# The causal mask of the diagonal pieces: from four products on TensorE to the operation on VectorE that takes the maximum

### Which function is being tuned?

```python
# _L2_attn_ref, H = 16 heads, D = 8, L = 1024
q, k, v = (to_heads(q), to_heads(k), to_heads(v))
scores = jnp.einsum('bhqd,bhkd->bhqk', q, k) * scale
scores = scores + alibi_bias(H, L)[None]      # -inf where key > query
attn = jax.nn.softmax(scores, axis=-1)
ctx = jnp.einsum('bhqk,bhkd->bhqd', attn, v)
```

### Which lines change?

The pieces on the diagonal are no longer masked by PE. GpSimd lays a mask of 512 columns in SBUF once (384 of zeros, then the 128 of the triangle), and DVE adds its last `keys` columns to the scores in the operation that takes the maximum. This operation takes one head at a time, reads the scores in PSUM and the mask in SBUF, writes the sums back to where the scores were, and gives one column of maxima. Pieces off the diagonal, the masks of the scores with keys on the partitions, and the order of the work stay as they were.

```diff
+        piece_mask = work[:, 6 * ARR:6 * ARR + CH]
+
+        def on_diagonal(a, m):
+            _, _, _, qt, pc, _ = a.pieces[m]
+            return a.causal and (pc + 1) * CH >= P * (qt + 1)
...
@@ def attention_products / piece(m), PE
-                diag = a.causal and (pc + 1) * CH >= P * (qt + 1)
                 at = a.duo(unit, duo)
                 for half in range(HALVES):
                     rows = slice(HALF * half, HALF * half + a.max_row)
                     last = pe.matmul(ps[:, 2 * a.buffer[use] + half, 0:keys],
                                      q_stack(a, qt // a.otiles)[rows, at, qt % a.otiles * P:(qt % a.otiles + 1) * P],
-                                     ks[rows, at, pc * CH:pc * CH + keys], start=True, stop=not diag)
-                if diag:
-                    last = both_masked(a.buffer[use], keys - P, 1)
+                                     ks[rows, at, pc * CH:pc * CH + keys], start=True, stop=True)
                 last.then_inc(s(n + "_mxmm"), 1)
...
@@ def maxima / piece(m), DVE
-                dve.tensor_reduce(columns[:, i % 2, :, duo, qt % a.otiles, pc], ps[:, buffer:buffer + 2, 0:keys], AX.X, ALU.max
-                                  ).then_inc(s(n + "_mx"), 1)
+                if on_diagonal(a, m):
+                    for half in range(HALVES):
+                        x = ps[:, buffer + half, 0:keys]
+                        last = dve.tensor_tensor_reduce(x, x, piece_mask[:, CH - keys:], 1.0, LOWEST, ALU.add, ALU.max,
+                                                        columns[:, i % 2, half, duo, qt % a.otiles, pc:pc + 1])
+                else:
+                    last = dve.tensor_reduce(columns[:, i % 2, :, duo, qt % a.otiles, pc], ps[:, buffer:buffer + 2, 0:keys], AX.X, ALU.max)
+                last.then_inc(s(n + "_mx"), 1)
...
@@ maxima, before the first piece, DVE
+            if a.causal:
+                dve.wait_ge(s("piece_mask"), 2)
...
@@ GpSimd, after the normalisation ahead of the attention
+            pool.wait_ge(s("ld_const"), 64)
+            pool.memset(piece_mask[:, 0:CH - P], 0.0).then_inc(s("piece_mask"), 1)
+            pool.tensor_copy(piece_mask[:, CH - P:], mask16[:, 1, 0, :]).then_inc(s("piece_mask"), 1)
             split_maxima(pool, A2)
```

### Where does the old version spend its time?

One profiled execution on the slowest core, in us unless ns is written; L12 is line 12 of the kernel. 1 busy time (PEld: TensorE's weight loads), 2 busy tenths in 40 slices (PEclk: granted clock), 3 DMA queues, 4 the chain that ended last, 5 costly groups with the idle time before them and its releaser, 6 DMA issues.

```text
span 598.4 us, 9441 instructions; the slowest of 8 cores (581.2 to 598.4 us)
## 1 busy us (share of the span) xinstructions
PE 511.9 (86%) x3754; PEld 267.8 (45%) x3754; DVE 383.9 (64%) x779; ACT 245.2 (41%) x369; POOL 57.3 (10%) x100
## 2 busy tenths in 40 slices
PE   3938877899976999999998899999967678999986
PEld 2437554585554444333434654444336222333334
DVE  3897865754546886778530465546589398999603
ACT  2621343220030454666675222222224206888862
POOL 1021111110100000000000100000014000110100
PEclk9958999878776686889989789999998777999998
DMA  8400006606048700000001528100005737000000
GB/s 236 125 1 0 2 1 153 216 8 138 1 135 186 103 2 4 2 2 4 4 1 41 186 41 172 36 0 0 1 18 169 178 74 108 3 3 2 2 2 10
DMA packets 23922, 35.42 MB, mean 59 GB/s; under 512 B 2862, under 2 KB 16886, under 8 KB 23598
## 3 DMA queue, kind: packets, MB, share of 16 engines
q1 hardware_dynamic: 23590, 34.36, 23.7%
q10 hardware_dynamic: 288, 0.46, 0.2%
HBM read 27.39 MB, written 7.27 MB: 58 GB/s over the span
## 4 chain that ended last, share of the span: by engine, by line
PE 54%; DVE 21%; issue 9%; ACT 6%; DMA 6%; POOL 2%; SPq 2%; POOLq 0%; ACTq 0%; DVEq 0%
PE ps L695 10%; DVE mcol L1299 5%; PE ps L677 5%; PE ps L943 5%; PE ps L952 5%; PE ps L652 5%; PE ps L954 5%; ACT work L1108 4%; DMA ks<-kd 3%; PE ps L902 3%; PE ps L707 2%; DVE stats L1360 2%; PE ps L594 2%; DVE xn L1371 2%; PE ps L636 2%
## 5 line engine op out<-in xcount | busy, mean ns | idle before, releaser
L1299 DVE TENSOR_REDUCE mcol<-ps 128x2 f32<-128x1024 f32 (+3 forms) x160 | 165.0, 1062 | 46.2 <-PE ps L636 24.6
L1108 ACT ACTIVATE work<-ps 128x1024 f32<-128x1024 f32 (+3 forms) x160 | 141.7, 899 | 76.0 <-PE ps L636 39.8
L695 PE MATMUL ps<-work 128*32 128x256 f32 (+2 forms) x1216 | 95.3, 389 | 4.6 <-ACT xn L1090 4.1
L652 PE MATMUL ps<-ks,qs 48*128 48x512 bf16 (+4 forms) x320 | 63.7, 401 | 12.2 <-DMA ks<-kd 4.7
L677 PE MATMUL ps<-qs,ks 51*128 51x256 bf16 (+2 forms) x448 | 61.1, 317 | 3.7 <-DMA qs<-mpart 1.7
L594 PE MATMUL ps<-ident 128*128 128x128 f32 x374 | 52.6, 307 | 0.5 <-ACT work L1079 0.5
L594 PEld LDWEIGHTS ps<-ident 128*128 128x128 f32 x374 | 51.6, 223 | 2.7 <-issue 2.7
L1780 POOL TENSOR_TENSOR rstd<-var,mhalf 128x4 f32<-128x4 f32 (+1 forms) x21 | 21.7, 1033 | 258.9 <-DVE var L1366 218.2
L677 PEld LDWEIGHTS ps<-qs,ks 51*128 51x128 bf16 (+1 forms) x448 | 16.9, 95 | 65.5 <-issue 43.9
L1646 DVE TENSOR_TENSOR work<-work,ps 128x512 f32<-128x512 f32 x32 | 22.0, 688 | 32.6 <-PE ps L954 29.3
L1243 ACT ACTIVATE work<-ps 128x512 f32<-128x512 f32 x32 | 18.9, 598 | 58.4 <-PE ps L952 58.4
(11 more groups left out here) (257 smaller groups left out, 635.0 us busy)
## 6 DMA issues: line engine op xcount, KB each, us to landing
work<-gates SPq DMA_DIRECT2D x22, 256.0 KB, 10.0
work<-in_vpad SPq DMA_DIRECT2D x2, 2048.0 KB, 12.2
w<-in_w SPq DMA_DIRECT2D x1, 3072.0 KB, 21.1
kd<-work SPq DMA_DIRECT2D x6, 384.0 KB, 3.3
ks<-kd SPq DMA_DIRECT2D x12, 192.0 KB, 5.7
ks<-kd SPq DMA_DIRECT2D x6, 384.0 KB, 8.6
kd<-work SPq DMA_DIRECT2D x6, 256.0 KB, 3.4
work<-in_wmod SPq DMA_DIRECT2D x1, 1152.0 KB
```

Source lines behind the costliest of these rows:

```text
L652: last = pe.matmul(ps[:, 2 * a.buffer[use] + half, 0:keys], q_stack(a, qt // a.otiles)[rows, at, qt % a.otiles * P:(qt % a.otiles + 1) * P ...
L695: last = pe.matmul(ps[row:row + STRIP, AV_BANK, lo:hi], v[:, unit // a.maps, kt + j, sl], pslots[:, k % PSLOTS, sl % HALVES, j * a.qwidth ...
L1108: act.activation(pslots[:, k % PSLOTS, :, f:CH], ps[:, buffer:buffer + 2, f:CH], ACT.Exp).then_inc(s(n + "_exp"), 1)
L1299: dve.tensor_reduce(columns[:, i % 2, :, duo, qt % a.otiles, pc], ps[:, buffer:buffer + 2, 0:keys], AX.X, ALU.max).then_inc(s(n + "_mx"), 1)
```

### What were the times without the change?

| | |
|---|---|
| time, median of 3 runs | 604.38 us (603.92 to 605.33) |
| the profiled execution, its own time | 600.24 us |
| its span, slowest core (5) | 598.4 us |
| spans of the cores | 581.2 to 598.4 us |
| PE busy | 511.9 us (86%) |
| PEld busy (weight loads, beside PE) | 267.8 us (45%) |
| DVE busy | 383.9 us (64%) |
| ACT busy | 245.2 us (41%) |
| POOL busy | 57.3 us (10%) |

### Faster or slower?

The edit cost 1.3% of the run time.

The kernel became slower: the ratio to the kernel before is 1.0126, with a 95% interval of 1.0076 to 1.0175, that is 7.6 us more (4.6 to 10.6) of 604, where 4 us less had been forecast. The medians of all 14 runs of each are 604.0 and 605.6 us; the ratio leaves out the executions in which one die was held back by a lower granted clock, among them the two that were profiled, before and after. The one after took 604.0 us, its span is 602.1 us in core 5.

What follows compares the result with a forecast made beforehand. PE was taken to pace the causal attention, DVE close behind, tied by three PSUM buffers. Steps 6 us less, beginning about 1.6 us more: net 4 to 5 us less, forecast 600.5 us, range 595 to 609; 0.58 for faster.

Steps and rivals of the forecast that it cites:

- What the new operation costs on DVE: Masked pieces on DVE: two operations over 512 instead of one maximum over 1024, 0.2 us more each, about 10 us for 50.
- The beginning gets later: Ahead of the steps, where DVE sets the pace: the first eight maxima add about 1.6 us, delaying all that follows.
- PE sets the pace: Causal attention steps: PE, with DVE close behind, bounds the 95 us stretch; without the products it needs about 89, 6 less.
- A lower granted clock may take a part back: With PE less busy, a lower granted clock may take back part of the gain; no size was given.

### Why was the prediction wrong?

The change made the kernel 1.26% slower (ratio 1.0076 to 1.0175), 7.6 us, where 4 us less was forecast. The main cause is the clock of TensorE. The steps of the causal attention (the scores computed again, their exponential, the product with the values) run beside most of the pieces; without the mask products among them, a core was granted half of the full clock (0.50) for 18.6 us of the steps instead of 7.8 us (mean of eight cores). By the stretch that took 17.9 us at full clock and 20.9 us with 6.8 us at 0.50, every us at the low clock cost 0.44 us, some 4.8 us in all, the largest term. The next is the new operation on DVE, 3.3 us; what the removal of the products gave at full clock was 2.1 us.

That the clock falls more often without the products is shown by intervention. With the products put back on PE, although DVE masked too, the low time was 4.9 us and the ratio 1.0057; put back only on the 50 pieces beside the steps, 7.1 us and 1.006. In every kernel without them it was 12.9 to 21.5 us, also where DVE took the plain maximum as before the change and no mask was added at all (15.7 us). The 4.8 us are an estimate from this low time, of one traced execution a kernel; the measured ratios with and without the products overlap in their intervals, and with the products put back on the first 14 pieces only the low time was 14.5 us but the ratio 1.0033 (0.9966 to 1.0100).

- **What the new operation costs on DVE: right.** The forecast took 0.2 us more for each masked piece (there are 64, of 128 queries and two heads each), by the time of a plain addition. The first eight pieces, which DVE alone paces, took 7.29 us instead of 5.95: 0.17 us each. A head of 512 elements took 0.65 us from start to start, about half of the 1252 ns that a TENSOR_TENSOR_SCAN over 512 took the earlier trace rows.
- **The beginning gets later: right in kind, a little small.** Forecast 1.6 us; up to the third set's maxima 2.2 us. Without the fused operation it was 0.0.
- **"PE sets the pace", so that the steps need 6 us less: this step failed.** The forecast took 50 pieces at 0.31 us off PE's 95 us and let the longer of two engine loads, plus some waiting, set the stretch. It read PE's load (19.9 of 20 us) in core 5, which was granted 0.81 there; at full clock PE was busy 19.5 of 20.5 us. At full clock the steps became 1.0 us shorter in all (a set, one of the eight parts of the attention, 20.5 to 20.2 us): the removal alone gave 2.1 us, measured with no mask on either engine, and the fused operation took 1.1 us back. PE's busy time was no measure of what could be gained: 20.1 us of mask products went, and PE's whole busy time fell from 511.9 to 509.1 us. Fills by PE and reads by DVE and ACT go through three shared buffers in turn, and relieving one engine shortens the round by a fraction. It holds for DVE too: 3.9 us a set taken off DVE, by letting it read half of the pieces off the diagonal, shortened a set by 0.9 us. That the buffers are what ties the engines is argued from this; no kernel with a fourth buffer was tried.
- **"A lower granted clock may take a part back": the direction was right, the size failed.** It was left out of the sum, with no number, and was the largest term. In core 1 the clock had stood at full for the whole of the steps before the change; after it, it fell three times, at 212, 294 and 314 us. The profile gave a sign of this ahead of time: in core 5 of the kernel before, the clock was 0.81 in a stretch where PE was busy 99% of the time, so a busy PE was no proof of a full clock. In the 6.8 us ahead of the second fall PE paused for 1.1 us at most. The longest pause at the same place before the change, where the clock held, was 1.1 us too, so the traces show no pause as the cause.

Against the forecast, the term of the steps was off by 5.0 us, that of the clock by 4.8 us and that of the beginning by 0.6 us. With all of them put right the sum is 2.2 - 1.0 + 4.8 = 6.0 us slower, inside the measured 4.6 to 10.6. What stays open is how the chip decides on a fall. PE's busy time ahead of one (5.34 of 6.8 us, 79 products) hardly differs from that at the same place before the change (5.47 us, 96 products), where the clock held. And falls differ from core to core of one kernel: before the change six of eight had at least one in the steps.

### What carries over to other kernels?

Work taken off an engine that is 95% busy (PE here, 19.5 of 20.5 us at full clock) is worth its time only if the engine sets the pace; where engines pass a few buffers around, take a fifth to a quarter of it until a run says more (here 0.5 of 2.5 us of products on PE and 0.9 of 3.9 us on DVE, for each set), and try which engine's relief comes through (here a lighter read by DVE on top of the change gave 0.9939 of the time before, where the change alone gave 1.0110 on the same chip). On PE, products that look like waste may be what keeps the clock up (here the low time was 4.9 to 7.8 us with them beside the steps and 12.9 to 21.5 us without): before removing them, look at the granted clock of every core in that stretch, and price a fall (here 3 us for each stretch of 7 us at 0.50 of the full clock) as a term of its own. What a change adds to the engine that paces the time ahead of the first step of a pipeline is paid in full, as here: 1.3 us more in the first eight pieces, and the beginning 2.2 us longer.

### What did the runs show of the hardware?

- The addition with a maximum over one head on DVE, scores in PSUM and mask in SBUF, took 316, 452, 588 and 718 ns for 128, 256, 384 and 512 float32 elements (the change, core 5). The reading of its result, 142 ns, started together with the operation over the next head: heads of 512 started 0.65 us apart.
- 256 more products on PE, of 20 us busy time, were not seen to make the kernel slower: ratio 1.0057 with them (1.0008 to 1.0106) and 1.0126 (1.0076 to 1.0175) and 1.0110 (1.0044 to 1.0175) without. The intervals overlap; the low time, 4.9 us against 18.6 and 21.5 us in one traced execution each, points the same way.
- A fall of the clock to 0.50 of full for 6.8 us made the stretch it fell in 2.4 to 3.0 us longer (17.5 to 19.9 us in the change, 20.2 to 23.0 us with products on the first 14 pieces only, 17.9 to 20.9 us before the change, 21.5 to 24.5 us with products beside the steps), although PE is only one of three engines that work there.
- Some cores were granted 0.81 of the full clock, from about 107 to 267 us with breaks: two before the change (4 and 5, not 6 and 7 of the same die) and six after it. In core 4 before the change the first three sets of the steps took 63.6 us, in core 1 at full clock 58.8 us.
